# Two routed feed-forwards around latent attention on one core: attention's constants loaded within the routed stage, a new order for the dense opening and for the stacks

### Which function is being tuned?

```python
x = L0_attn_x                                   # 16 sequences x 512 tokens x 256
x = x + 0.5 * ffn(layernorm(x))                 # 64 experts, 8 for each token, at most 160 tokens each
x = x + attn(layernorm(x))                      # 16 heads in a latent space of 32, causal
x = x + 0.5 * ffn(layernorm(x))

def ffn(x):                                     # x: 8192 x 256
    shared = swiglu(x, shared_w1, shared_w2)    # 256 -> 2*768 -> 256
    gates = softmax(x @ wg.T)
    w, idx = top_k(gates, 8); w = w / w.sum(-1, keepdims=True)
    y = for each expert: swiglu of its first 160 tokens, weighted by w, added back to its tokens
    return shared + y

def attn(x):
    q, k, v = split(x @ c_attn_w.T + c_attn_b)
    q, k, v = q @ q2l_w.T + q2l_b, k @ kv2l_w.T + kv2l_b, v @ kv2l_w.T + kv2l_b   # each head: 16 -> 32
    q, k = rotate(q), rotate(k)
    att = softmax(causal((q @ wqk_w.T + wqk_b) @ k.T * 32 ** -0.5))
    return (att @ v @ l2o_w.T + l2o_b) @ c_proj_w.T + c_proj_b
```

### Which lines change?

- Attention's constants and the setup's operands get their own place, over the buffers that only the dense stage of the first feed-forward uses. SyncE issues their 19 loads in the routed stage, behind the loads of its group 2. Attention's block then issues only the load of x.
- The first feed-forward no longer waits at its end for its last additions; SyncE (before the load of x), GpSimd and VectorE (before the first normalization) wait for them within attention instead. GpSimd's fills of v and of the stacks move behind the first normalization.
- The dense opening: w1 is split in two pieces, the one that the first up-projection needs first; the up-projections of block 0 start before its routing, which is spread between the products, and so is the turning and routing of block 1.
- Stacks: the 12 pieces go by part (high by high, low k, low q) instead of by head, each part with a wait of its own; the k rotation and its parts move one slot earlier.

```diff
@@ -312,10 +348,10 @@
                     sp.dma_start(xin[b.odd][:], token_major(src, b.i)).then_inc(x_in[b.odd], 16)
                 load_x(Blk(0, 0))
-                sp.dma_start(ident[:], a["ident"]).then_inc(first_in, 16)
-                sp.dma_start(wg_sb[:], a["wg"]).then_inc(first_in, 16)
-                sp.dma_start(w1, a["sw1"]).then_inc(first_in, 16)
+                sp.dma_start(ident[:], a["ident"]).then_inc(ident_in, 16)
+                sp.dma_start(w1, a["sw1"]).then_inc(w1_in, 16)
                 load_x(Blk(0, 1))
+                sp.dma_start(wg_sb[:], a["wg"]).then_inc(const_in, 16)
                 for dst, s in ((tri_f, a["tri"]), (w2, a["sw2"])):
                     sp.dma_start(dst[:], s).then_inc(const_in, 16)
...
@@ -348,8 +384,8 @@
                 def keep_counts():
-                    sp.dma_start(cend_dram, cend[:]).then_inc(cend_kept, 16)
-                    sp.wait_ge(cend_kept, 16)
+                    sp.dma_start(cend_dram, cend[:]).then_inc(pad_kept, 16)
+                    sp.wait_ge(pad_kept, 16 * 4)
                     sp.dma_start(cend_all[:, 0:2 * GRP, :],
...
@@ -394,7 +430,14 @@
                     for k in range(GRP):
                         sp.wait_ge(e_down_ready, GRP * (g - 1) + k + 1)
                         load_expert(k, g)
-                sp.wait_ge(pad_kept, 16 * 3)
+                    if g == 2 and load_next:
+
+                        sp.wait_ge(out_ready, 2 * NBLK)
+                        for b in range(2):
+                            sp.wait_ge(tables_kept[b], 48 * (NBLK // 2))
+                            sp.wait_ge(out_kept[b], 16 * (NBLK // 2))
+                        load_next(sp)
+                sp.wait_ge(pad_kept, 16 * 4)
                 for b in range(2):
                     sp.wait_ge(tables_kept[b], 48 * (NBLK // 2))
...
@@ -462,7 +505,8 @@
                         add_y(g, k)
                 every_group(group)
-                pool.wait_ge(y_added, 32 * E)
+                if not load_next:
+                    pool.wait_ge(y_added, 32 * E)
...
@@ -497,6 +541,8 @@
                     need(pe, h_ready, b.i * FC + f - 1)
                     if f == 0:
                         pe.wait_ge(xT_split, b.i + 1)
+                    if first(b) and f < 2:
+                        pe.wait_ge(w1_split, f + 1)
                     for half, dst in ((0, up1[f % 2]), (1, up2[f % 2])):
                         o = half * F + f * P
...
@@ -568,14 +614,30 @@
                         last = pe.transpose(back[0:TAIL, C + c * P:C + (c + 1) * P], yT[:, c, P:CAP], ident[:])
                     last.then_inc(back_ready, 1)
-                pe.wait_ge(first_in, 16 * N_FIRST)
+                pe.wait_ge(ident_in, 16)
                 turn_x(Blk(0, 0))
-                logits(Blk(0, 0))
-                pe.wait_ge(const_in, 16 * N_CONST)
-                pe.wait_ge(set_up, 2)
-                ranks(Blk(0, 0))
+
+                def first_turn(b):
+                    up(b, 0)
+                    pe.wait_ge(const_in, 16 * N_CONST)
+                    logits(b)
+                    up(b, 1)
+                    up(b, 2)
+                    up(b, 3)
+                    pe.wait_ge(w1_split, 3)
+                    ranks(b)
+                    up(b, 4)
+                    turn_x(b.plus(1))
+                    up(b, 5)
+                    logits(b.plus(1))
+                    downs(b, 0)
+                    downs(b, 1)
+                    ranks(b.plus(1))
                 def turn(b, more):
+                    if first(b):
+                        first_turn(b)
+                        return
                     if more:
                         turn_x(b.plus(1))
...
@@ -639,14 +701,27 @@
                     act.activation(silu[f % 2][:], up2[f % 2][:], ACT.Silu).then_inc(silu_ready, 1)
                 std_of(Blk(0, 0))
-                act.wait_ge(first_in, 16 * N_FIRST)
-                act.activation(w1_hi[:], w1, ACT.Copy).then_inc(w1_hi_ready, 1)
+                act.wait_ge(w1_in, 16)
+                act.activation(w1_piece(w1_hi[:], 0), w1_piece(w1, 0), ACT.Copy).then_inc(w1_hi_ready, 1)
                 out_xT(Blk(0, 0))
                 split_xT(Blk(0, 0))
+                act.activation(w1_piece(w1_hi[:], 1), w1_piece(w1, 1), ACT.Copy).then_inc(w1_hi_ready, 1)
                 std_of(Blk(0, 1))
-                exps(Blk(0, 0))
                 def turn(b, more):
+                    if first(b):
+                        silus(b, 0)
+                        silus(b, 1)
+                        exps(b)
+                        silus(b, 2)
+                        silus(b, 3)
+                        silus(b, 4)
+                        out_xT(b.plus(1))
+                        silus(b, 5)
+                        split_xT(b.plus(1))
+                        exps(b.plus(1))
+                        std_of(b.plus(2))
+                        return
                     if more:
                         out_xT(b.plus(1))
                     silus(b, 0)
...
@@ -893,20 +968,41 @@
                 ln_stats(Blk(0, 0))
                 ln_apply(Blk(0, 0))
+
+                def lo_w1(k):
+                    dve.wait_ge(w1_hi_ready, k + 1)
+                    dve.tensor_tensor(w1_piece(w1_lo[:], k), w1_piece(w1, k), w1_piece(w1_hi[:], k).bitcast(F32),
+                                      ALU.subtract).then_inc(w1_split, 1)
+
+                lo_w1(0)
+                lo_xT(Blk(0, 0))
+                lo_w1(1)
                 ln_stats(Blk(0, 1))
-                dve.wait_ge(w1_hi_ready, 1)
-                dve.tensor_tensor(w1_lo[:], w1, w1_hi[:].bitcast(F32), ALU.subtract)\
-                   .then_inc(set_up, 1)
-                route_a(Blk(0, 0))
-                dve.wait_ge(const_in, 16 * N_CONST)
-                dve.tensor_copy(tri[:], tri_f[:]).then_inc(set_up, 1)
-                route_b(Blk(0, 0))
-                route_c(Blk(0, 0))
-                lo_xT(Blk(0, 0))
-                ln_apply(Blk(0, 1))
-                cum_out(Blk(0, 0))
                 def turn(b, more):
+                    if first(b):
+                        product(b, 0)
+                        ln_apply(b.plus(1))
+                        product(b, 1)
+                        route_a(b)
+                        product(b, 2)
+                        route_b(b)
+                        dve.wait_ge(const_in, 16 * N_CONST)
+                        dve.tensor_copy(tri[:], tri_f[:]).then_inc(w1_split, 1)
+                        route_c(b)
+                        product(b, 3)
+                        cum_out(b)
+                        product(b, 4)
+                        product(b, 5)
+                        route_a(b.plus(1))
+                        lo_xT(b.plus(1))
+                        ln_stats(b.plus(2))
+                        route_b(b.plus(1))
+                        ln_apply(b.plus(2))
+                        route_c(b.plus(1))
+                        cum_out(b.plus(1))
+                        out_sum(b)
+                        return
                     if not more:
                         dve.wait_ge(e_const_in, 16 * e_N_CONST)
                         tiles_of(0)
...
@@ -984,6 +1081,9 @@
 QUARTERS = BATCH * HC
 AHEAD = 3
 FIRST_QUARTER, LAST_QUARTER = -AHEAD - 1, QUARTERS + 3
+
+
+PIECES = [(r, h) for r in range(3) for h in range(4)]
...
+class Held:
+
+
+
...
+        def load(sp):
+            n = 0
+            for dst_, s in ((ident[:], a["ident"]), (wq_rows, a["wq_rows"]), (wk_rows, a["wk_rows"]),
+                            (latq_w, a["latq"]), (latk_w, a["latk"]), (cols[:], a["cols"]),
+                            (cos[:], a["cos"]), (sin[:], a["sin"]), (qk_w[:], a["qkw"]),
+                            (kv8, a["kv8"]), (l2o8, a["l2o8"]), (bmask, a["bmask"]),
+                            (wv, a["wv"]), (bv[:], a["bv"]), (kvb[:], a["kvb"]), (wp[:], a["wp"]),
+                            (mask[:], a["mask"])):
+                sp.dma_start(dst_, s).then_inc(const_in, 16)
+                n += 1
+            sp.dma_start(l2ob, a["l2ob"].unsqueeze(0).to_broadcast([P, C])).then_inc(const_in, 16)
+            sp.dma_start(pbias[:], a["pbias"].unsqueeze(0).to_broadcast([P, C])).then_inc(const_in, 16)
+            assert n + 2 == N_CONST
+
...
@@ -1153,8 +1359,8 @@
         pv_ready = sem("pv_ready")
         o_out = sem("o_out")
         xres_ready = sem("xres_ready")
-        N_CONST = 19
-
+
+        N_SET = 10
         order = [x for q, s in all_slots() for x in ring_slot(q, s)]
         place = {x: n for n, x in enumerate(order)}
         by_dve = {x: n for n, x in enumerate(x for q, s in all_slots() for x in vector_slot(q, s))}
...
@@ -1181,19 +1387,8 @@
                     need(sp, ln_ready, i)
                     sp.dma_start(xin[:], token_major(src, i)).then_inc(x_in, 16)
+                sp.wait_ge(src_added, 32 * E)
                 load_x(0)
...
@@ -1203,17 +1398,20 @@
                         for odd in range(2):
```

(215 more changed lines are left out.)

### What did one profiled run look like?

The page is one execution under the profiler, slowest core; times in us unless marked ns, Lnnn a source line. Parts: engine busy times, 40 slices in busy tenths (PEclk is TensorE's granted clock), DMA queues, the critical chain, the costliest instruction groups (busy, mean ns, idle before and its releaser), DMA issues. The chain is left out here.

```text
span 3657.7 us, 58614 instructions
## 1 busy us (share of the span) xinstructions
PE 3410.6 (93%) x21064; PEld 2881.5 (79%) x21064; DVE 1749.3 (48%) x5879; ACT 1241.3 (34%) x2158; POOL 1416.3 (39%) x1459
## 2 busy tenths in 40 slices
PE   7999999999999579899899899969999999999998
PEld 6888889999999446566566666648888889999998
DVE  5555532323332257777767667645555433232332
ACT  3333311111111135555555555543333311111111
POOL 0000025545554356665656556520000045555553
PEclk9999999999999789999999999979999999999999
DMA  3222267888877255555555555542222278888884
GB/s 118 75 77 73 77 213 259 266 261 268 268 254 245 57 126 148 146 139 151 150 136 140 147 135 143 136 131 78 78 77 74 67 274 268 264 265 263 268 268 138
DMA packets 270752, 614.57 MB, mean 168 GB/s; under 512 B 55792, under 2 KB 178736, under 8 KB 253360
## 3 DMA queue, kind: packets, MB, share of 16 engines
q1 hardware_dynamic: 233136, 553.71, 47.1%
q0 software_dynamic: 37376, 57.71, 8.2%
HBM read 404.02 MB, written 71.99 MB: 130 GB/s over the span
## 5 line engine op out<-in xcount | busy, mean ns | idle before, releaser
L548 PE MATMUL d_up<-d_e_xT,d_held_w 128*128 128x160 f32 x6144 | 866.4, 299 | 1.3 <-ACT d_e_xT L675 1.3
L548 PEld LDWEIGHTS d_up<-d_e_xT,d_held_w 128*128 128x128 f32 x6144 | 842.6, 190 | 3.3 <-issue 2.2
L412 POOL TENSOR_TENSOR d_e_unused<-d_e_unused 128x1 f32<-128x1 f32 x192 | 51.0, 266 | 1533.0 <-DVE d_cum_idx L829 986.0
L1595 DVE CUSTOM_DVE_ANT_0 at_ring<-at_ring,at_mask 128x512 f32<-128x512 f32 (+3 forms) x1024 | 491.6, 510 | 286.2 <-PE at_ring L1279 284.9
L880 DVE TENSOR_TENSOR d_e_hT<-d_up,d_e_silu 128x480 f32<-128x480 f32 x256 | 168.3, 657 | 864.8 <-ACT d_e_silu L684 864.8
L558 PE MATMUL d_down<-d_e_hT,d_held_w 128*128 128x160 f32 x3072 | 440.6, 300 | 6.1 <-DVE d_e_hT L880 2.0
L558 PEld LDWEIGHTS d_down<-d_e_hT,d_held_w 128*128 128x128 f32 x3072 | 423.3, 190 | 12.8 <-issue 12.8
L1431 ACT ACTIVATE at_prob<-at_score 128x512 f32<-128x512 f32 (+1 forms) x704 | 374.5, 561 | 132.8 <-PE at_score L1326 128.6
L1279 PE MATMUL at_ring<-at_stacks 96*128 96x512 f32 (+3 forms) x1024 | 324.9, 372 | 98.5 <-DMA at_stacks<-at_parts 73.9
L684 ACT ACTIVATE d_e_silu<-d_up 128x480 f32<-128x480 f32 x256 | 146.0, 570 | 761.4 <-PE d_up L548 761.4
L1279 PEld LDWEIGHTS at_ring<-at_stacks 96*128 96x128 f32 x1024 | 192.5, 206 | 261.8 <-DMA at_stacks<-at_parts 87.6
(11 more groups left out here) (203 smaller groups left out, 5161.3 us busy)
## 6 DMA issues: line engine op xcount, KB each, us to landing
d_held_w<-in_experts SPq DMA_DIRECT2D x128, 2304.0 KB, 9.9
at_stacks<-at_parts SPq DMA_DIRECT2D x768, 128.0 KB, 2.4
xtab<-d_xln SPq DMA_DIRECT2D x32, 512.0 KB, 3.4
at_rot_ks<-at_lat_k SPq DMA_DIRECT2D x128, 128.0 KB, 2.2
at_rot_qs<-at_lat_q SPq DMA_DIRECT2D x128, 128.0 KB, 2.1
d_xin<-in_x SPq DMA_DIRECT2D x16, 512.0 KB, 5.3
d_xres<-in_x SPq DMA_DIRECT2D x16, 512.0 KB, 4.6
x<-d_xout SPq DMA_DIRECT2D x16, 512.0 KB, 3.1
```

The costliest lines, as they stand in the source:

```text
L548: last = pe.matmul(dst[:, j * CAP:(j + 1) * CAP], e_w1[k][:, c, o:o + P], e_xT[:, c, k, :], start=(c == 0), stop=(c == CC - 1))
L1595: last = dve.tensor_tensor_reduce(w[:, j * width:(j + 1) * width], w[:, j * width:(j + 1) * width], mask[:, BLK - width:BLK], -1.0, 3.0e38 ...
```

### How long did it take before?

| | |
|---|---|
| Time, median of 3 runs (lowest to highest) | 3665.89 us (3658.76 to 3671.38) |
| Profiled execution, its own time | 3659.52 us |
| Span of the profile | 3657.7 us |
| Mean granted clock of TensorE, share of full speed | 0.965 |
| TensorE busy | 3410.6 us (93%) |
| VectorE, ScalarE, GpSimd busy | 48%, 34%, 39% |
| DMA, mean over the span | 168 GB/s |

### Did it help?

New time over old: 0.9903, so faster.

| | before | after |
|---|---|---|
| Time, median of 7 runs (lowest to highest) | 3662.48 us (3657.37 to 3671.38) | 3628.38 us (3620.81 to 3644.31) |
| Ratio after to before, 95% interval | | 0.9903 (0.9889 to 0.9917) |
| Span of the profile | 3657.7 us | 3626.7 us |
| Mean granted clock of TensorE | 0.965 | 0.968 |

The account below looks back on a forecast made before the run. The prediction held that TensorE waits rather than works where the change acts; setup 11, first stacks 2, quarters' stacks 18 and openings 10 sum to 41 us, taking 3666 to 3625 us, range 3600 to 3650.

Parts of the forecast that it names:

- Setup: Between routed stage and attention: with constants already there, the setup's second half starts near 1237.5 instead of 1248.4, 11 us gained.
- TensorE could start the setup soon after its own last work: Start of attention's setup: early constants remove TensorE's 23.95 us standstill after its last routed work; no separate gain given.
- the load of x still waits for the last additions: Start of attention: this wait keeps the normalization's statistics beginning at about 1230.3; no separate gain given.
- the normalization binds next: Attention's setup: rstd ready at about 1235, then VectorE does the remaining splits, estimated at 2.5 us, before the second half.
- Stacks in the quarters: Attention's quarters: high parts issued first take off 35 waits of about 0.7 us, 25 us, counted as 18 us.
- first stacks: Start of attention, after the setup: the first stacks come slightly earlier, 2 us by estimate.
- The k steps one slot earlier: Quarters, slower case: exponentials held up, TensorE waits 0.8 us longer in each of 64, 51 us; 3704 us; slower 0.03.
- Dense openings: Both dense openings: first up-projection near 15 instead of 29.74; of 15 us 5 counted for each, 10 together.
- The constants hidden beside the expert weights: Routed stage: loading attention's constants beside the expert weights should be hidden; no size given.

### Why was the prediction right, and where its terms were off?

The main cause of the outcome is that two waits were taken away. In attention, SyncE waited 53 times in 64 quarters, 38.8 us in all, for the low part of q before it issued the first of a quarter's 12 copies into the stack, of which eight don't need that part. With nothing but the order of the copies changed and each kind waiting only for its own operand, the kernel took 25 us (20 to 30) less than before; with the same order and the old waits it took 0.9995 (0.9984 to 1.0005) of the time before. Ahead of attention, TensorE waited 23.95 us for the last of 19 constants. With the whole change the second half of attention's setup came 13.0 us closer to the last routed work (20.42 us behind it, not 33.40); with the load of the constants put back into attention it was at its old distance (33.75). All together, 34 us.

- Setup, forecast 11 us: the profiles show 13.0, of which 1.4 us come from leaving out the wait for the last additions (put back, it left a distance of 21.79 us). The forecast was that TensorE could start the setup soon after its own last work, and that the statistics of the normalization would then bind, as the load of x still waits for the last additions. Two steps of this failed. TensorE started 9.22 us after its last work, when the barrier between the blocks opened. And the load of x was issued as the barrier opened, at 1224.80, so the additions held nothing there; VectorE began the statistics behind its own splits. That the normalization binds next was right: TensorE waited another 2.35 us for VectorE ahead of the second half. That its factor was ready at 1234.2, where about 1235 was forecast, and the second half came at 1236.03, where 1237.5 was forecast, is in part luck, as other waits set these times.
- Stacks in the quarters, forecast 18 us, and first stacks, forecast 2 us: right in mechanism; the size is known only roughly. The reasoning was 35 waits of TensorE times 0.7 us, 25 us, with a discount for the next wait. Timed against the kernel before in its own series (3669.89 us), the new order and waits gave 25 us; against that kernel's time in the other two series (3662.48 and 3662.31 us) it would be 17 us. In the profiles the stretch from the second half of the setup to the last transposition of row maxima took 1158.74 and 1157.65 us with the old waits, and from 1140.31 to 1147.13 us in six profiles with the new ones: 10.5 to 18.4 us less, where the two terms together are 20. The part ahead of the quarters shrank with the stacks' order alone too, without the new setup (56.82 us instead of 60.74), so the first stacks' term belongs to this cause. With the whole change it shrank by only 1.7 us, and the first matmul on a stack came no earlier there (41.26 us after the second half's start, 41.12 before).
- The k steps one slot earlier, in the prediction a danger to the exponentials, did neither good nor harm that can be told apart (0.9927 of the time before with them, 0.9932 without); TensorE's waits for ScalarE's exponentials were 18.1 us before and 18.6 after.
- Dense openings, forecast 10 us (5 of the 15 us by which the first up-projection moves, in each of two): this term failed. The prediction took 10 of each 15 us off for stalls and for the routing's own work, and that was too little: the waits moved behind the earlier start and hardly shrank. The first up-projection did start near 15 us, but TensorE's waits in the opening were 20.6 us after and 21.3 before. The routing of block 0, now between the products, takes VectorE until 35.9 us, and TensorE had done the up-projections queued ahead of the ranks at 30.0, so it stood 6.03 us; it waited another 3.5 us for the low part of x. The turning of block 2 came 1.7 and 1.4 us earlier in the two openings. With the ranks one up-projection later, the stall fell by 3.5 us and the turning of block 2 came 1.75 us earlier still.
- What the openings won was given back. In the first feed-forward 1.5 us went between that turning and the down-projections of the last dense block: TensorE was busy there 447.1 us instead of 444.8, both at a granted clock of 1.00, and a matmul of the up-projections took some 3 ns longer (the three products 405, 394 and 393 ns instead of 402, 391 and 390). Four profiles with the new opening and its buffers all show the longer matmuls, and four with the old ones the shorter. The second feed-forward doesn't have the difference, and what makes it was not tried. In the second feed-forward the gain went in the last dense block, where TensorE waits for VectorE, and VectorE for the first gathered rank rows (5.95 us before, 7.59 after). In three profiles with this opening the first routed work ended at 1215.6 to 1216.1 us, in four with the old one at 1214.2 to 1215.7.
- The constants hidden beside the expert weights: right. From the second turning of gathered rows to the last routed work the routed stage took 687.4 us before and 687.6 us after.

So the forecast gain of 41 us is 7 above the 34 measured, and the openings' 10 us, of which next to nothing came, are more than that difference; the setup gave 2 us more than its term. The stacks carry the result by the mechanism that was given for them, and the setup by its main step, that the late load of the constants was what TensorE waited for. That the openings' failure did not show in the total is owed to the width of the range, 3600 to 3650 us.

The Trainium skill, "DMA: Bandwidth & Descriptors", section "Anatomy of one DMA — SWDGE (gpsimd) path", states that DMA engines do not wait on semaphores, and that any such wait takes place on the issuing sequencer before dispatch. The trace agrees for SyncE's queue: all copies behind the wait for the low part of q came later, those that need only the high parts too (0.79 us between the row maxima and the first piece, 0.12 us once the wait was gone). The Trainium skill, same page, section "Rules for kernel authors", advises to issue a DMA early and wait on its semaphore late; the idle time ahead of the setup, 23.95 us with the late issue and 9.22 us with the early one, agrees.

### What carries over to other kernels?

Where one queue issues copies in order, as SyncE does here, a wait in front of a batch of copies delays every copy behind it; give each copy only its own wait and issue first those whose operands come first, and price the change by how often the consumer waits for the batch. Constants of a later stage can be loaded in an earlier one if dead buffers hold them, but look which wait ends next: of TensorE's 23.95 us here, the barrier left 9.22 and VectorE's statistics another 2.35. Work pulled forward on the busiest engine is worth only what its waits lose in sum, so add up the waits of the stretch before and after instead of comparing first starts.

### What did the runs show that was not expected?

With no wait for the additions, the barrier still opened 3.98 us after GpSimd's last instruction of the routed stage (5.32 us with the wait put back): the issue of the last indirect DMA ended at 1220.81 and attention's first instruction of GpSimd ran at 1224.79. What holds it there was not tried.

Taking 38.8 us of waits from SyncE took only 10.0 us from TensorE's waits for stacks in the quarters with the whole change, and 6.6 us with the stacks' order and waits alone. The same matmuls of TensorE were also busy for a shorter time, by 8.7 us and 5.8 us, both at a mean granted clock of 0.94. Together with the shorter way to the quarters this comes to 14 us for the order and waits alone, where 25 us were timed. The 7 us by which the kernel before was slower in that series than in the others would account for most of the difference; what made it slower stays open.
